# A fast-weight layer whose inputs are made chunk by chunk on the chip, and two expert layers whose transfers wait for single blocks

## The chip, the cores and the metric

The kernel runs on one core of one Trainium2 chip. A core has a matrix engine (TensorE, PE in the profile), a vector engine (VectorE, DVE), a scalar engine (ScalarE, ACT), a general engine (GpSimd, POOL), a sync engine that issues most transfers (SyncE, SP) and 16 DMA engines. Each engine runs its own list of instructions in order, and semaphores order the lists among one another. The metric is the device time of one execution in microseconds (us), lower is better.

## What is computed

The input is x of shape 4 x 1024 x 128. Four layers are added to it one after the other, each on the layer-normalised x:

```python
x = x + fast_weights(layernorm(x))      # qkv_w, norms, lr_proj, w0, w1, w2
x = x + experts(layernorm(x))           # 8 experts, 2 per token, capacity 1.25
x = x + causal_attention(layernorm(x))  # 16 heads of 8
x = x + experts(layernorm(x))
```

The first layer, cut to what matters:

```python
q, k, v = split(h @ qkv_w.T)            # 4 heads of 32
q, k = l2_normalize(rms_norm(q, q_norm_w)), l2_normalize(rms_norm(k, k_norm_w))
lr = softplus(h @ lr_proj_w.T + lr_proj_b + BASE_LR_INV)   # 3 rates per head
for each chunk of 256 tokens, one after the other:
    o = W1 (silu(W0 q) * (W2 q))
    sg = silu(W0 k); hidden = sg * (W2 k); dhid = W1' v
    dw1 = sum(v * hidden * l1); dw0 = sum(dgba * k * l0); dw2 = sum(dhid * sg * k * l2)
    W0, W1, W2 = renorm(W + newton_schulz5(dw))            # five matrix steps
```

An expert layer takes for each token its two best experts, drops tokens beyond an expert's capacity of 640, and adds g * u @ down with g = silu(x @ gate) and u = x @ up, weighted by the token's two shares.

## The kernel before, in words

The program has five stages, with a barrier of all engines between them: `fast_weight_inputs` (L34), `fast_weight_stage`, `expert_stage` for moe1, `causal_attention_stage`, `expert_stage` for moe2.

`fast_weight_inputs` goes over the 4 batches, each 1024 tokens as 8 tiles of 128. For a batch VectorE takes the statistics of the rows (L248, L251) and normalises them (L260) with roots from GpSimd (L137); TensorE turns them (L213) and multiplies them by q, k, v and rate weights, 396 columns, into four banks of PSUM (L225); ScalarE copies these out (L175) and squares them (L181, L185); VectorE scales q and k (L269), sums squares (L271, L275), and makes the rates and the factor of each head (L277 to L318) and normalises the heads (L320); GpSimd multiplies k, v and k by the rates (L153). The results go to two arrays in DRAM: `tok` (the three rated products, tokens on partitions) and `turned` (q, k and v, features on partitions). Each is made for all 4 chunks before the next stage starts.

`fast_weight_stage` loops over the 4 chunks of 256 tokens, all 4 batches at once. At a chunk's start SyncE loads `Tkv`, `tok` and `Tq` from DRAM. The state is turned on TensorE (`turn_state`, L553, L556) and laid out by ScalarE and VectorE (`distribute`, L503 to L508 and L681, L683). Then come the backward pass (L572, L573), the gradients (L585) and five Newton steps for three weight groups g. A step on TensorE: three products of Y with itself (L638), three products of A with itself (L645), and three updates (L654, L612); VectorE makes A from the first (L704), a scaled copy T (L709), and M from the second and T (L713); ScalarE copies X and Y for the next step (L532, L534). The queries of the batches stand at fixed places: batch 0 ahead of the steps, batches 1 and 2 inside steps 1 and 3, batch 3 behind the steps (`query`, L598; `output`, L605). The last chunk has queries only. Order inside an engine is the order of the code; the Fori loops of this stage run over the chunks.

`expert_stage` sorts the tokens into 16 lists: 8 experts for the first choice and 8 for the second, each of 640 slots in 5 tiles, worked as two blocks of 3 and 2 tiles (PER = 2). GpSimd writes rows to their slots with indirect transfers (L963): 32 for the first choice at the start, 32 for the second in 8 groups of four between the lists. SyncE loads the slots of a list into one of six buffers (RING = 6, L918) and stores the results of each block (L926). GpSimd fetches the results back to token order (L972), again 32 for the first choice in 8 groups during lists 8 to 15 and 32 for the second after them, and VectorE adds them with their shares (L1246). `y_done` counts the blocks whose result ScalarE has copied out (L1006). The rules that the change touches are these lines of SyncE and of GpSimd:

```python
def load(i):
    if i % EXPERTS == 0:
        sp.wait_ge(slots_written[i // EXPERTS], TILE_COUNT * 16)
    if i >= RING:
        sp.wait_ge(t_psum, (i - RING + 1) * PER)
```

## Time and profile before

| | us |
|---|---|
| median of 3 runs | 1720.27 (1719.85 to 1721.71) |
| profiled execution | 1718.21 |
| its span in the trace | 1716.4 |
| stage 1, `fast_weight_inputs` | 0 to 130.3 |
| stage 2, `fast_weight_stage` | 130.3 to 510.5 |
| stage 3, moe1 | 510.5 to 763.4 |
| stage 4, attention | 763.4 to 1465.0 |
| stage 5, moe2 | 1465.0 to 1716.4 |
| busy over the span: PE, DVE, ACT, POOL | 1201.3, 955.1, 659.6, 535.0 |

The profile is of one execution, so a duration read from it belongs to 1718.21, not to the median. Busy shares over the whole span mix five stages with different limits; the questions here are asked of single stages and single waits. In a timeline row the part in square brackets is how long the engine had been idle before the row, and the instruction or transfer that ended the wait. "PEclk" is the mean clock that TensorE was granted, as a share of full speed.

### The profile page before, as it was taken

What the parts mean: (1) busy time and instruction counts of PE and PEld (TensorE: products, weight loads), DVE (VectorE), ACT (ScalarE), POOL (GpSimd) and SP (SyncE); (2) the same over time, 40 slices, a digit from 0 to 9 for tenths busy, and PEclk for the clock granted to TensorE, in tenths of its full rate; (3) what the DMA queues carried; (4) which work ended last, traced back from release to release, by engine and by line L of the source; (5) the groups of instructions that cost most, each with busy time, mean ns of one, the idle gap of its engine ahead of it and who ended that gap; (6) DMA issues with size and microseconds to landing.
All of it is one profiled execution on the core that took longest, in us unless ns stands there. A gap on an engine that the chain in (4) does not pass through costs nothing. (4 is left out here: it accounts for less than half of the span.)

```text
span 1716.4 us, 26875 instructions
## 1 busy us (share of the span) xinstructions
PE 1201.3 (70%) x9321; PEld 821.4 (48%) x9406; DVE 955.1 (56%) x2142; ACT 659.6 (38%) x1085; POOL 535.0 (31%) x593
## 2 busy tenths in 40 slices
PE   4534976968744398503799998999899998329770
PEld 2322865947634398502244444444444443329770
DVE  5865555555517343425777766667677670643352
ACT  4542222222201153202166655765576666104330
POOL 2434004040224554753015002400240000264466
PEclk9656988988865598755699999999999999559885
DMA  1439211011021225240000001001000100213533
GB/s 46 153 148 371 119 38 61 0 37 61 13 57 49 86 76 158 78 121 2 11 19 8 14 13 40 7 7 44 8 7 7 33 6 1 69 54 110 146 87 92
DMA packets 111650, 105.50 MB, mean 61 GB/s; under 512 B 9264, under 2 KB 95664, under 8 KB 110640
## 3 DMA queue, kind: packets, MB, share of 16 engines
q1 hardware_dynamic: 100224, 85.63, 15.6%
q0 software_dynamic: 8192, 16.79, 3.4%
q10 hardware_dynamic: 3120, 1.57, 0.3%
q8 instruction: 70, 1.15, 0.3%
q14 instruction: 44, 0.36, 0.1%
HBM read 49.17 MB, written 50.59 MB: 58 GB/s over the span
## 5 line engine op out<-in xcount | busy, mean ns | idle before, releaser
L1819 DVE TENSOR_REDUCE att_mx<-att_ps 128x1 f32<-128x512 f32 (+3 forms) x608 | 383.3, 659 | 160.0 <-PE att_ps L1709 114.1
L1587 ACT ACTIVATE att_prob<-att_ps 128x1024 f32<-128x1024 f32 (+3 forms) x384 | 297.6, 810 | 205.8 <-PE att_ps L1721 144.8
L1706 PE MATMUL att_ps<-att_kT,att_q1T 128*128 128x512 bf16 (+3 forms) x713 | 220.7, 338 | 35.9 <-DVE att_mx L1819 13.9
L1718 PE MATMUL att_ps<-att_q2T,att_kT 128*128 128x512 bf16 (+3 forms) x738 | 187.9, 328 | 3.2 <-ACT att_prob L1587 1.2
L1706 PEld LDWEIGHTS att_ps<-att_kT,att_q1T 128*128 128x128 bf16 x768 | 74.3, 98 | 199.4 <-DVE att_mx L1819 147.2
L1732 PE MATMUL att_pso<-att_prob,att_v 128*32 128x512 f32 (+3 forms) x1536 | 163.9, 499 | 1.3 <-issue 1.3
L963 POOL DMA_INDIRECT slots<-moe_rows,moe_place_i x128 | 123.1, 962 | 108.9 <-ACT moe_ys L1006 44.6
L972 POOL DMA_INDIRECT moe_fetched<-results,moe_fetch_i x128 | 129.6, 1012 | 83.4 <-issue 34.7
L1238 DVE TENSOR_TENSOR moe_hid<-moe_gated,moe_ps_u 128x256 f32<-128x256 f32 (+1 forms) x128 | 62.1, 485 | 140.7 <-ACT moe_gated L1016 140.7
L1482 POOL CAST att_qm_rows<-att_nm 128x32 bf16<-128x32 f32 x48 | 15.6, 324 | 371.5 <-DVE att_nm L1828 367.3
L1721 PE MATMUL att_ps<-att_mask,att_identb 128*128 128x128 bf16 x512 | 102.2, 221 | 1.5 <-ACT att_prob L1587 0.8
L1709 PE MATMUL att_ps<-att_mask,att_identb 128*128 128x128 bf16 x512 | 99.8, 223 | 2.7 <-DVE att_mx L1819 2.1
L1718 PEld LDWEIGHTS att_ps<-att_q2T,att_kT 128*128 128x128 bf16 x768 | 71.9, 98 | 49.9 <-ACT att_prob L1587 12.5
L1016 ACT ACTIVATE moe_gated<-moe_ps_g 128x256 f32<-128x256 f32 (+1 forms) x128 | 56.0, 438 | 82.2 <-PE moe_ps_u L1085 82.2
L1095 PE MATMUL moe_ps_y<-expert_wd,moe_hid 128*128 128x128 f32 x640 | 82.1, 276 | 0.0
L1095 PEld LDWEIGHTS moe_ps_y<-expert_wd,moe_hid 128*128 128x128 f32 x640 | 79.2, 193 | 0.0
L461 POOL TENSOR_TENSOR fw_wn<-fw_ssq,fw_half 128x20 f32<-128x20 f32 x3 | 10.6, 3532 | 200.9 <-DVE fw_ssq L676 200.9
L1246 DVE SCALAR_TENSOR_TENSOR moe_xb<-moe_fetched,moe_share,moe_xb 128x128 f32<-128x128 f32 x128 | 34.6, 345 | 67.8 <-DMA moe_fetched<-results,moe_fetch_i 67.8
L1072 PE MATMUL moe_ps_t<-moe_ident,moe_xs 128*128 128x128 f32 x160 | 30.0, 291 | 56.8 <-DMA moe_xs<-slots 56.8
L704 DVE TENSOR_TENSOR fw_A<-fw_banks,fw_block_ones 128x512 f32<-128x512 f32 x45 | 31.1, 691 | 62.7 <-PE fw_banks L638 62.7
L1034 PE MATMUL moe_ps_t<-moe_ident,moe_rows 128*128 128x128 f32 x64 | 15.7, 427 | 61.2 <-DVE moe_rows L1125 61.2
L513 ACT ACTIVATE fw_qth<-fw_banks 128x512 f32<-128x512 f32 x16 | 9.6, 597 | 126.8 <-PE fw_banks L598 126.8
...
## 6 DMA issues: line engine op xcount, KB each, us to landing
...
```

Of the source, the lines that this page charges most:

```text
L963: pool.indirect_dma_start(slots, bass.IndirectOffsetOnAxis(ap=place_i[b][:, j, k:k + 1], axis=0), rows[:, b * tiles + j], None).then_inc(s ...
L972: pool.indirect_dma_start(fetched[k][:, b * tiles + j], None, results[k], bass.IndirectOffsetOnAxis(ap=fetch_i[b][:, j, k:k + 1], axis=0)) ...
L1016: nc.scalar.activation(gated[k][:, 0:size], ps_g[k][:, 0:size], ACT.Silu).then_inc(silu_done, 1)
L1095: last = nc.tensor.matmul(ps_y[n % 2][:, j], hid[n % 2][k][:, j * P:(j + 1) * P], wd[:, e, k], start=(k == 0), stop=(k == 1))
L1238: nc.vector.tensor_tensor(hid[n % 2][k][:, 0:size], gated[k][:, 0:size], ps_u[k][:, 0:size], ALU.mult).then_inc(hid_done, 1)
L1587: nc.scalar.activation(prob[(2 * n + pair) % 4][:, :, 0:size], ps2[pair][:, :, 0:size], ACT.Exp, scale=SCORE_SCALE).then_inc(exp_done, 1)
L1706: last = nc.tensor.matmul(out, q1T[t % 2][:, j * P:(j + 1) * P], kT[t][h + k][:, 512 * c:512 * c + size], start=True, stop=not diagonal)
L1709: last = nc.tensor.matmul(out[:, size - P:size], identb[:], mask[:, 0], start=False, stop=True)
L1718: last = nc.tensor.matmul(ps2[pair][:, h, 0:size], kT[t][2 * pair + h][:, i * P:(i + 1) * P], q2T[t % 2][:, first:first + size], start=Tru ...
L1721: last = nc.tensor.matmul(ps2[pair][:, h, 0:P], identb[:], mask[:, 1], start=False, stop=True)
L1732: last = nc.tensor.matmul(pso[32 * h:32 * h + 32, first:512], v1[:, i * HEADS + QUAD * t + h, :], prob[(2 * n + h // 2) % 4][:, h % 2, 0:5 ...
L1819: nc.vector.reduce_max(mx[:, c, j, h:h + g], ps1[unit % 2][:, 0:g * size].rearrange("p (g n) -> p g n", g=g), AX.X).then_inc(max_done, 1)
```

## The change

There are three parts.

First, the stage `fast_weight_inputs` is gone, with its two DRAM arrays. `fast_weight_stage` makes the inputs of chunk 0 at its start, and those of chunk c + 1 inside the Newton steps of chunk c: the rows are turned after the gradients, projected in step 0 (four tiles on either side of the second products, in two banks that the queries also use), summed on VectorE after steps 0 and 1, made into rates and factors after steps 2 and 3, and turned in steps 2 (v) and 4 (k, then q). The scaling of q and k by the norm weights and the normalisation of the heads are GpSimd's now, where VectorE did them; the normalisation of the rows is ScalarE's. `Tq` has two buffers. The Fori loops of the stage are written out.

Second, GpSimd's groups of four indirect transfers (32 transfers in 8 groups, in either half of the lists) waited each for a whole list; now group 1 waits until the first block's input has been split (`lo_done`), groups 2 and 3 for one and two blocks of results, and group g from 4 on for 2(g - 2) blocks.

Third, SyncE's load of list i + 6 stood behind the results of list i; now the loads of lists 8 to 15 stand behind the results of the list three before them, and the loads of lists 6 and 7 where they were.

```diff
-def fast_weight_inputs(nc, x_in, tok_out, t_out, w_in, lr_bias, norm_w, consts):
...
-def fast_weight_stage(nc, x_in, x_out, tok_in, t_in, w_start, consts, expert):
+def fast_weight_stage(nc, x_in, x_out, w_in, lr_bias, norm_w, w_start, consts, expert):
...
+            load_rows(0)
...
+            sp.wait_ge(xn_done, 1)
+            load_rows(1)
...
-                wait(sp, dw_psum, c + 1)
-                load_kv(c + 1)
-                load_tok(c + 1)
...
+            for c in range(LAST):
+                if c + 2 <= LAST:
+                    sp.wait_ge(xn_done, c + 2)
+                    load_rows(c + 2)
                 store_x(c)
-                load_q(c + 1)
...
+            def scale_heads(c):
+                pool.wait_ge(raw_done, (c + 1) * CT)
...
+                nc.gpsimd.tensor_tensor(raw[:, :, 0:2 * D], raw[:, :, 0:2 * D], nw[:].unsqueeze(1).broadcast_to([P, CT, 2 * D]), ALU.mult).then_inc(qk_scaled, 1)
...
+            def normalize_heads(c):
+                pool.wait_ge(factor_done, c + 1)
...
+                nc.gpsimd.tensor_tensor(heads, heads, factor[:].rearrange("p (a k) h -> p a (k h)", k=2).unsqueeze(3).broadcast_to([P, CT, 2 * FW_HEADS, FW_D]),
+                                        ALU.mult).then_inc(heads_done, 1)
...
+            def rated(c):
+                pool.wait_ge(lr_done, c + 1)
...
+                for first, n, i in ((2 * D, 2, 1), (D, 0, 0), (D, 1, 2)):
...
+                    last = nc.gpsimd.tensor_tensor(tok[:, :, n * D:(n + 1) * D].rearrange("p a (h d) -> p a h d", d=FW_D),
+                                                   raw[:, :, first:first + D].rearrange("p a (h d) -> p a h d", d=FW_D), rate, ALU.mult)
+                last.then_inc(tok_done, 1)
...
+            rsqrt(0)
...
+            scale_heads(0)
+            normalize_heads(0)
+            rated(0)
+            rsqrt(1)
...
+                scale_heads(c + 1)
+                normalize_heads(c + 1)
+                if c + 1 < LAST:
+                    rated(c + 1)
+                    rsqrt(c + 2)
...
+            def copy_projections(c):
+                for a in range(CT):
+                    act.wait_ge(w_psum, c * CT + a + 1)
+                    nc.scalar.activation(raw[:, a], banks[:, SPARE + a % 2, 0:W], ACT.Copy)
+                    nc.scalar.activation(squares[:, a], banks[:, SPARE + a % 2, 0:2 * D], ACT.Square).then_inc(raw_done, 1)
...
+            normalize(0)
+            copy_xt(0)
+            copy_projections(0)
+            act.wait_ge(setup, SETUP)
+            square_heads(0)
+            exponential(0)
+            roots(0)
+            logarithm(0)
+            copy_turned(0, 2, 0)
+            copy_turned(0, 1, 2)
+            copy_turned(0, 0, 4)
+            normalize(1)
...
+                    if it == 0:
+                        copy_projections(c + 1)
...
+                    if it == 1:
+                        square_heads(c + 1)
+                        if c + 1 < LAST:
+                            exponential(c + 1)
+                    if it == 2:
+                        if c + 1 < LAST:
+                            copy_turned(c + 1, 2, turns(c))
+                        roots(c + 1)
+                        if c + 1 < LAST:
+                            logarithm(c + 1)
+                    if it == 4:
+                        if c + 1 < LAST:
+                            copy_turned(c + 1, 1, turns(c) + 2)
+                        copy_turned(c + 1, 0, turns(c) + (4 if c + 1 < LAST else 0))
                 query_tanh(c, BATCH - 1)
...
+            def project(c, tiles):
+                for a in tiles:
+                    if a >= 2:
+                        pe.wait_ge(raw_done, c * CT + a - 1)
+                    nc.tensor.matmul(banks[:, SPARE + a % 2, 0:W], xT[:, a * P:(a + 1) * P], w[:], start=True, stop=True).then_inc(w_psum, 1)
...
+            turn_rows(0)
+            pe.wait_ge(xt_done, 2)
+            project(0, range(CT))
+            pe.wait_ge(setup, SETUP)
+            pe.wait_ge(raw_done, CT)
+            turn(0, 2)
+            turn_state(0)
+            pe.wait_ge(heads_done, 1)
+            pe.wait_ge(t_done, 2)
+            turn(0, 1)
+            pe.wait_ge(t_done, 4)
...
+                turn_rows(c + 1)
...
+                    if it == 0:
+                        pe.wait_ge(o_done, c * BATCH + 1)
+                        project(c + 1, range(4))
+                    if it == 1:
+                        pe.wait_ge(raw_done, (c + 2) * CT)
+                    if it == 2 and c + 1 < LAST:
+                        pe.wait_ge(o_done, c * BATCH + 2)
+                        turn(c + 1, 2)
+                    if it == 3 and c + 1 < LAST:
+                        pe.wait_ge(t_done, turns(c) + 2)
...
+                    if it == 4:
+                        pe.wait_ge(o_done, c * BATCH + 3)
+                        pe.wait_ge(heads_done, c + 2)
+                        if c + 1 < LAST:
+                            turn(c + 1, 1)
+                            pe.wait_ge(t_done, turns(c) + 4)
...
+                    if it == 0:
+                        project(c + 1, range(4, CT))
...
+            def sums_of_rows(c):
+                dve.wait_ge(raw_done, (c + 1) * CT)
...
+                    nc.vector.tensor_tensor(z[:], raw[:, :, 3 * D:W], bias[:].unsqueeze(1).broadcast_to([P, CT, L]), ALU.add)
...
+                    nc.vector.scalar_tensor_tensor(za[:], z[:], -1.0, z[:], ALU.mult, ALU.max).then_inc(z_done, 1)
...
+                nc.vector.reduce_sum(ms[:], squares.rearrange("p a (k d) -> p (a k) d", d=D), AX.X).then_inc(raw_sums, 1)
...
+            sums_of_rows(0)
+            sums_of_heads(0)
+            one_and_u(0)
+            factors(0)
+            rates(0)
+            statistics(1)
...
+                    if it == 0:
+                        sums_of_rows(c + 1)
+                    if it == 1:
+                        sums_of_heads(c + 1)
+                        if c + 2 <= LAST:
+                            statistics(c + 2, range(4))
+                    if it == 2:
+                        if c + 1 < LAST:
+                            one_and_u(c + 1)
+                        factors(c + 1)
+                    if it == 3:
+                        if c + 1 < LAST:
+                            rates(c + 1)
+                        if c + 2 <= LAST:
+                            statistics(c + 2, range(4, CT))
...
-                if i + RING < LISTS:
-                    load(i + RING)
+                ahead = RING if i + RING < EXPERTS else 3
+                if i + ahead < LISTS and (ahead == RING or i + ahead >= EXPERTS):
+                    load(i + ahead)
...
+            GROUP_OF = 4
+            def behind_lists(first_list, group):
+                if group == 1:
+                    pool.wait_ge(lo_done, first_list * PER + 1)
+                if group > 1:
+                    pool.wait_ge(y_done, first_list * PER + (group - 1 if group < 4 else 2 * (group - 2)))
...
-                        if k == 1 and j % 4 == 0 and 2 * b + j // 4 >= 1:
-                            pool.wait_ge(y_done, (2 * b + j // 4) * PER)
+                        if k == 1 and j % GROUP_OF == 0:
+                            behind_lists(0, 2 * b + j // GROUP_OF)
...
-                        if k == 0 and j % 4 == 0 and 2 * b + j // 4 >= 1:
-                            pool.wait_ge(y_done, (EXPERTS + 2 * b + j // 4) * PER)
+                        if k == 0 and j % GROUP_OF == 0:
+                            behind_lists(EXPERTS, 2 * b + j // GROUP_OF)
```

Three places in the order of the instructions follow. The first is TensorE in the first Newton step of the first chunk. `fw_banks` is PSUM, `fw_Y` and `fw_A` the step's matrices. Before:

```order
L638 MATMUL fw_banks<-fw_Y 128x128 x4
L406 REGISTER_ALU
L638 MATMUL fw_banks<-fw_Y 128x128 x4
L645 MATMUL fw_banks<-fw_A 128x128 x12
L654 MATMUL fw_banks<-fw_X,fw_M 128x64 x4
```

After, where `fw_w` are the projection weights, `fw_arena` holds the turned rows, and `fw_thirds` holds A, T and M:

```order
L513 MATMUL fw_banks<-fw_Y 128x128 [waits fw_xy_done]
L513 MATMUL fw_banks<-fw_Y 128x128 x3
L394 MATMUL fw_banks<-fw_w,fw_arena 128x396 [waits fw_o_done]
L394 MATMUL fw_banks<-fw_w,fw_arena 128x396
L394 MATMUL fw_banks<-fw_w,fw_arena 128x396 [waits fw_raw_done] x2
L537 MATMUL fw_banks<-fw_thirds 128x128 [waits fw_a_done]
L537 MATMUL fw_banks<-fw_thirds 128x128 x3
...
L394 MATMUL fw_banks<-fw_w,fw_arena 128x396 [waits fw_raw_done] x4
L548 MATMUL fw_banks<-fw_X,fw_thirds 128x64 [waits fw_m_done]
```

Eight projections now stand in the step, four ahead of the second products and four behind them; six of them wait for ScalarE's evictions (`fw_raw_done`).

The second place is VectorE at the end of a step without a query. Before, the first step of the first chunk, with the next step's first operation as the last row:

```order
L709 SCALAR_TENSOR_TENSOR fw_T<-fw_A,fw_eyes 128x512
L713 SCALAR_TENSOR_TENSOR fw_M<-fw_banks,fw_T 128x512 [waits fw_aa_psum]
L703 ISA
L704 TENSOR_TENSOR fw_A<-fw_banks,fw_block_ones 128x512 [waits fw_a_psum]
```

After, the end of step 2, where `fw_y`, `fw_dd` and `fw_one` belong to the rates and `fw_factor` to the heads:

```order
L679 SCALAR_TENSOR_TENSOR fw_thirds<-fw_thirds,fw_eyes 128x512
L683 SCALAR_TENSOR_TENSOR fw_thirds<-fw_banks,fw_thirds 128x512 [waits fw_aa_psum]
L618 TENSOR_SCALAR fw_y<-fw_u 128x96 [waits fw_ln_done,fw_u_done]
L620 TENSOR_SCALAR fw_dd<-fw_y 128x96
L622 TENSOR_SCALAR fw_one<-fw_dd 128x96
...
L598 TENSOR_SCALAR fw_factor<-fw_hn 128x64 [waits fw_heads_done,fw_rms_done,fw_roots_done]
L600 RECIPROCAL fw_factor<-fw_factor 128x64
...
L674 TENSOR_TENSOR fw_thirds<-fw_banks,fw_block_ones 128x512 [waits fw_a_psum] x3
```

Thirteen small operations on 64 or 96 columns now stand between the last M of step 2 and the first A of step 3.

The third place is SyncE in moe1, around the load of the ninth list, which is the one that waits for `moe1_slots_written1`. Before:

```order
L918 DMA moe_xs<-slots 128x5x128 [waits moe1_t_psum]
L926 DMA results<-moe_ys 128x3x128 [waits moe1_y_done]
L926 DMA results<-moe_ys 128x2x128 [waits moe1_y_done]
L918 DMA moe_xs<-slots 128x5x128 [waits moe1_t_psum,moe1_slots_written1]
L926 DMA results<-moe_ys 128x3x128 [waits moe1_y_done]
```

After:

```order
L915 DMA moe_xs<-slots 128x5x128 [waits moe1_t_psum]
L923 DMA results<-moe_ys 128x3x128 [waits moe1_y_done]
L923 DMA results<-moe_ys 128x2x128 [waits moe1_y_done]
L923 DMA results<-moe_ys 128x3x128 [waits moe1_y_done]
L923 DMA results<-moe_ys 128x2x128 [waits moe1_y_done]
L923 DMA results<-moe_ys 128x3x128 [waits moe1_y_done]
L923 DMA results<-moe_ys 128x2x128 [waits moe1_y_done]
L923 DMA results<-moe_ys 128x3x128 [waits moe1_y_done]
L923 DMA results<-moe_ys 128x2x128 [waits moe1_y_done]
L915 DMA moe_xs<-slots 128x5x128 [waits moe1_t_psum,moe1_slots_written1]
```

Between the load of the eighth list and that of the ninth the results of one list stood before, and those of four lists stand now.

## Rows read from the trace of the kernel before

**Rows 1.** Table by stage: stretch, its length, each engine's busy time, clock, DMA.
```profile
core 0: us, PE busy (x) PEld busy (x) DVE busy (x) ACT busy (x) POOL busy (x), PEclk, DMA share, GB/s
0.00:130.30 130.30, 59.56 (x192) 38.99 (x192) 89.48 (x189) 64.29 (x81) 43.55 (x34) 0.71 0.32 116
130.30:510.50 380.20, 278.08 (x2518) 230.70 (x2518) 201.39 (x336) 84.86 (x209) 83.91 (x77) 0.84 0.22 82
```

**Rows 2.** Timeline of stage 1: start, length, engine, line, operation, count, idle before.
```profile
0.99 0.45 SPq L112 DMA_DIRECT2D prep_xb<-in_x  x1
...
5.07 1.65 DVE L248 BATCH_NORM_STATS2 prep_stats<-prep_xb 128x6 f32<-128x128 f32 x8 [5.07 <-DMA prep_xb<-in_x]
...
12.04 1.94 PE L213 MATMUL prep_psT<-prep_ident,prep_xn 128*128 128x128 f32 x8 [12.04 <-DVE prep_xn L260]
...
16.44 8.20 PE L225 MATMUL prep_psW<-prep_w,prep_xT 128*128 128x396 f32 x16 [2.46 <-ACT prep_xT L170]
...
36.27 2.93 PE L225 MATMUL prep_psW<-prep_w,prep_xT 128*128 128x396 f32 x8 [1.02 <-ACT prep_raw L175]
...
39.03 1.04 PE L213 MATMUL prep_psT<-prep_ident,prep_raw 128*128 128x128 f32 x8
```

**Rows 3.** Timeline of two Newton steps of the first chunk, TensorE and VectorE.
```profile
205.84 2.94 PE L638 MATMUL fw_banks<-fw_Y 128*128 128x128 f32 x24
...
216.07 2.94 PE L638 MATMUL fw_banks<-fw_Y 128*128 128x128 f32 x24
...
217.26 0.69 DVE L704 TENSOR_TENSOR fw_A<-fw_banks,fw_block_ones 128x512 f32<-128x512 f32 x1 [3.48 <-PE fw_banks L638]
...
229.59 2.61 PE L638 MATMUL fw_banks<-fw_Y 128*128 128x128 f32 x21
```

**Rows 4.** Timeline at the start of stage 2, distribution and first backward matmul.
```profile
138.60 1.69 ACT L503 ACTIVATE fw_wb<-fw_state 32x256 f32<-32x256 f32 x4 [1.35 <-DVEq L719]
...
143.55 2.05 PE L572 MATMUL fw_banks<-fw_wb,fw_Tkv 128*128 128x512 f32 x2 [2.75 <-DVE fw_w1b L683]
```

**Rows 5.** Groups of stage 1 by line and shape: count, busy us, mean ns.
```profile
L153 POOL TENSOR_TENSOR prep_tok<-prep_qkn,prep_lr 128x1024 f32<-128x1024 f32 x8 | 15.4, 1952 | 19.3 <-DVE prep_qkn L320 19.3
...
L275 DVE TENSOR_REDUCE prep_hs<-prep_qk_sq 128x64 f32<-128x2048 f32 x4 | 9.1, 2267 | 0.4 <-ACT prep_qk_sq L185 0.4
...
L181 ACT ACTIVATE prep_raw_sq<-prep_raw 128x2048 f32<-128x2048 f32 x4 | 7.6, 1911 | 0.3
```

**Rows 6.** Timeline of VectorE's small operations in the fourth batch, first and next.
```profile
106.64 0.20 DVE L277 TENSOR_SCALAR prep_y<-prep_u 128x96 f32<-128x96 f32 x1
...
113.71 2.29 DVE L320 TENSOR_TENSOR prep_qkn<-prep_qk,prep_factor 128x2048 f32<-128x2048 f32 x1
```

**Rows 7.** Timeline of stage 1, VectorE's product without and with GpSimd beside it.
```profile
25.73 2.28 DVE L269 TENSOR_TENSOR prep_qk<-prep_raw,prep_nw 128x2048 f32<-128x2048 f32 x1
...
47.66 3.87 POOL L153 TENSOR_TENSOR prep_tok<-prep_qkn,prep_lr 128x1024 f32<-128x1024 f32 x2 [4.42 <-DVE prep_qkn L320]
...
49.64 4.03 DVE L269 TENSOR_TENSOR prep_qk<-prep_raw,prep_nw 128x2048 f32<-128x2048 f32 x1
```

**Rows 8.** Timeline at the first query of the last chunk, TensorE.
```profile
475.17 3.75 PE L598 MATMUL fw_banks<-fw_Tq,fw_wb 128*128 128x256 f32 x8 [7.19 <-issue]
```

**Rows 9.** Timelines around the ninth list, in moe1 and in moe2.
```profile
651.91 0.90 PE L1072 MATMUL moe_ps_t<-moe_ident,moe_xs 128*128 128x128 f32 x3 [9.71 <-DMA moe_xs<-slots]
...
1590.34 0.96 POOL L963 DMA_INDIRECT slots<-moe_rows,moe_place_i  x1 [1.57 <-ACT moe_ys L1006]
...
1596.66 0.96 POOL L963 DMA_INDIRECT slots<-moe_rows,moe_place_i  x1 [1.58 <-ACT moe_ys L1006]
...
1605.62 0.90 PE L1072 MATMUL moe_ps_t<-moe_ident,moe_xs 128*128 128x128 f32 x3 [9.66 <-DMA moe_xs<-slots]
```

**Rows 10.** The loads of lists in moe1, issue to landing.
```profile
DMA to landing us min/median/max: 2.8/3.9/5.4
```

**Rows 11.** Timeline at the end of moe2, VectorE's sums and GpSimd's fetches.
```profile
1660.08 6.38 DVE L1246 SCALAR_TENSOR_TENSOR moe_xb<-moe_fetched,moe_share,moe_xb 128x128 f32<-128x128 f32 x24
...
1662.34 4.95 POOL L972 DMA_INDIRECT moe_fetched<-results,moe_fetch_i  x1 [0.30 <-issue]
```

932 lines of the change are left out of this document (421 added, 511 removed).

## The prediction

> **What bounds the kernel now.** I read the table by stage first, then the timelines at the places that the change touches. The table [rows 1] shows the two stretches in question. The first (0 to 130.30 us) makes the inputs of the fast-weight layer; no engine is busy there for more than 89.48 of its 130.30 us (VectorE), so it is a chain of waits. The second is the fast-weight layer itself, TensorE 278.08 of 380.20 us. Behind them come an expert layer, the attention, which isn't touched, and another expert layer.
>
> In the timeline of the first stretch [rows 2] the reader is to see one batch walk from engine to engine: rows landed at 5.07, first turn on TensorE at 12.04, projections from 16.44. In the Newton steps the picture is the reverse [rows 3]: a step starts at 205.84, the next at 216.07 and, as that one holds a query, the one after at 229.59; TensorE works almost without a hole, 10.2 and 13.5 us a step. VectorE idles 3.48 us ahead of a step. So work that goes onto TensorE there costs its full time, and small work on other engines up to about 3.5 us a step costs nothing.
>
> **Part 1: the front.** Today the first backward matmul stands at 143.55 [rows 4]. Afterwards it needs only chunk 0's inputs. Its chain, with durations of today's rows:
> - Rows landed: 5.07 for one load today; four loads now, so three more issues of 0.45 [rows 2]: 6.4.
> - To the first turn: 12.04 - 5.07 = 6.97 [rows 2], and two more small GpSimd operations, an estimate of 0.8: 14.2.
> - To the first projection: 16.44 - 12.04 = 4.40: 18.6.
> - Eight projections: 8.20 [rows 2], now over two banks in place of four and with a square beside each copy; between 8.2 and 10.6 (a third more), I take 9.4, and 0.9 for the last copy and square, whose 652 columns are a third of the 2048 that take 1.9 [rows 5]: 28.9.
> - GpSimd scales the heads: twice the 1.95 of its 1024-column product [rows 5], 3.9. Then VectorE's sums of rows, taken like its sums of heads at 2.3, ScalarE's squares 1.9, VectorE's sums of heads 2.3 [rows 5]: 39.3.
> - VectorE's 17 small operations, 113.71 - 106.64 = 7.07 [rows 6], with GpSimd's normalisation of the heads, another 3.9, among them: 50.3.
> - GpSimd's three rated products, 3 x 1.95 = 5.9: 56.2. Then the rsqrt and normalisation of the second chunk's rows, which stand ahead of the state's distribution on GpSimd and ScalarE: the 6.97 above less 1.65 of statistics [rows 2], 5.3: 61.5. From distribution to first backward, 143.55 - 138.60 = 4.95 [rows 4]: 66.4.
>
> Gain 143.5 - 66.4 = 77.1. Bounds: 82 where VectorE's sums and rates lie beside GpSimd's products in place of behind them (2.3 and 1.7) and the projections take 8.2; 72 where they take 10.6 and one more product of 3.9 falls on the path.
>
> **Part 2: the price in the Newton steps.** The next chunk's inputs are now made inside. At the full clock four projections take 2.93 and eight turns 1.04 [rows 2]. With two banks the third must wait for the first's eviction, so I take 3.1 for four. For chunks 1 and 2: step 0, 2 x 3.1 = 6.2; step 1, 0.5, since VectorE's row sums, late behind GpSimd's scaling, then find a query step with room; step 2, one turn, 1.1; between steps 2 and 3, 13 of the 17 small operations on VectorE, 7.07 x 13/17 = 5.4 against 3.48 idle, 1.9; step 4, two turns and between them an eviction of 0.9 (two copies of 512 columns, a quarter of 1.9 each), 3.1. Sum 12.8, twice. The last chunk has no rates and one turn: 7.3. Together +32.9.
>
> What the trace does not show is how GpSimd's long products sit beside Newton's VectorE operations. The nearest rows [rows 7]: a 2048-column product of VectorE takes 2.28 alone and 4.03 when a GpSimd product of two operands runs beside it. From below: TensorE's own time alone, 24 (three times 5.9 of projections, five turns of 1.04, and 1). From above: every GpSimd product, 13.7 us a chunk (7.8 for the last), holds the path in full: 32.9 + 35.1 = 68. I take 32.9, near the lower end, since only one of three kinds of VectorE operation in a step has both operands in SBUF, and keep both ends.
>
> **Part 3: the last chunk's query.** TensorE idles 7.19 ahead of it [rows 8], against 2.75 after the same turn of the state in the first chunk [rows 4]; the excess, 4.4, is the load of Tq, which goes. What is late next is the distribution itself.
>
> **Part 4: the expert layers.** TensorE stands 9.71 and 9.66 us ahead of the ninth list [rows 9], waiting for its load. That load waits on SP for all second-half scatters; the last group of these starts at 1596.66, behind the seventh list's results [rows 9]. The groups are 1596.66 - 1590.34 = 6.32 apart. The change ties the last to the tenth block, two lists earlier: 1584.0; four transfers of 0.96 + 0.30 later, 1589.0, landed by 1590.5 (an estimate). A load lands 3.9 us later, 5.4 at most [rows 10]: 1594.4 to 1595.9, and TensorE comes free at 1605.62 - 9.66 = 1595.96. So the whole gap goes, just. Results of earlier lists no longer stand behind that wait on SP.
>
> At the end a part is given back. Today VectorE's run of 24 sums from 1660.08 to 1666.46 holds one indirect transfer of GpSimd for 4.95 us, to 1667.29 [rows 11]; the second fetches follow 0.30 later. Moved 9.66 forward, and with all 32 sums in one run (32 x 0.266 = 8.5), the run ends at 1658.9, and the held transfer, now the first of the second fetches, ends 0.8 later at 1659.7. The second can start at 1660.0, where today's second (1667.59 + 1.26) moved forward would be 1659.2. So 0.9 is lost: -8.8 a layer, -17.5 for both. Bounds: -26 (third rival) and -14.5, where the ninth list still waits the 1.5 between median and maximum.
>
> **Sum.** -77.1 + 32.9 - 4.4 - 17.5 = -66.1. The profiled execution took 1718.2, so 1652.1; it stands 2.1 under the median of 1720.3, so 1654. With the parts' ends, and up to 40 for the steps, the likeliest case reaches from 1640 to 1668.
>
> **A rule weighed.** The rows [rows 11] say that a run of VectorE operations with two SBUF operands holds GpSimd's transfer. The Trainium skill, "SBUF — State Buffer", section "Who interferes with whom", says that such an operation takes only the read side of the ports that the two engines share, while descriptors need the write side, which it marks as inferred. By that rule the transfer isn't held and the time is that of the third rival; the row of 4.95 against 0.96 elsewhere [rows 9, 11] speaks against it.
>
> **Rivals.**
> 1. *GpSimd's products hold VectorE in every step* (+68 in place of 32.9). For it: [rows 7]. Against it: VectorE's idle time, and that an operation is held only when it comes up behind a product. Time 1654 + 35 = 1689. Chance 0.13.
> 2. *The loads of the second lists come late*, being issued three lists ahead in place of six. For it: 5.4 at most against the 5.4 left in part 4. If each of seven lists waits 1.5, in two layers, +21: 1675. Against it: a list lasts 6.32, and only the ninth is that tight. Chance 0.08.
> 3. *The fetches at the end aren't held*: the transfer of 4.95 waited for something other than VectorE. Then the second fetches start where the last results land, by my estimate 3.2 earlier than today's after the shift, in place of 0.9 later: -4.1 a layer, 1654 - 8 = 1646. Against it: the end of the held transfer follows that of the run [rows 11]. Chance 0.11.
> 4. *Slower: TensorE's clock falls in the Newton steps.* The new waits for evictions and for GpSimd open holes in a stretch that is full today; the granted clock is 0.84 over that stage and 0.71 in the first, where TensorE idles more [rows 1]. At 1.2 in place of 2.4 GHz a step of 10.2 takes twice that. The gain of 66 is used up by the seventh of the 15 steps (7 x 10.2 = 71); with all of them the time is 1654 + 153 = 1807. Against it: the holes I count are about 1 us each in steps of 12 to 17 us. Chance 0.05.
>
> The forecast has 0.63. Changes within 0.2% of the time before, about 3.4 us, can't be told from none. All cases but the fourth are faster: 0.94; the fourth gives slower 0.05, and 0.01 lies between. The range that holds 8 in 10 reaches from 1628 (the likeliest case's lower end with the third rival's 8, and 4 for a front that overlaps better than its bound) to 1692 (the first rival and its neighbourhood).
>
> **What would show it.** First backward matmul near 66 in the new timeline: later than 72 or sooner than 61 means that part 1's chain is wrong. The first Newton step of a chunk some 6 us longer than a plain one, no idle VectorE between steps 2 and 3, all steps at the full clock. No idle time of TensorE above 1 us ahead of the ninth list in either layer. A first transfer of the second fetches that is several us long and ends with VectorE's run. The forecast is wrong if the Newton steps of a chunk grow by over 20 us, or if the ninth list still waits.

## The result, and the profile after

The changed kernel takes 1631.5 us, the median of 8 runs (1627.86 to 1638.21), against 1721.27 of the kernel before, timed beside it (8 runs, 1719.85 to 1723.04). The ratio is 0.948, interval 0.9464 to 0.9496. The forecast was 1654, with a range of 1628 to 1692; the time lies inside that range and 8.5 below the end of the likeliest case's own, 1640.

| | before | after | forecast of the difference |
|---|---|---|---|
| span of the profiled execution | 1716.4 | 1628.3 | -66.1 |
| start to first backward matmul | 143.55 | 64.11 | -77.1 |
| backward pass and gradients: from there (in chunks 1 and 2 from the turn of the state) to the first Newton step | 38.48, 43.84, 43.86 | 37.63, 41.35, 41.41 | 0 (here -5.8) |
| Newton steps: from the first to the turn of the state, three chunks | 65.09, 65.23, 65.83 | 74.91, 74.55, 71.68 | +32.9 (here +25.0) |
| last chunk: turn of the state to the first query | 9.29 | 4.62 | -4.4 |
| moe1, moe2 | 252.9, 251.3 | 241.0, 241.6 | -8.8 each |
| attention | 701.7 | 699.7 | 0 |

The rest, +0.4, lies in the queries of the last chunk. Negative differences are time saved. The table by stage after the change, with the columns of [rows 1], shows the front and the rest of the fast-weight layer.

```profile
0.00:64.11 64.11, 16.68 (x84) 10.13 (x84) 30.91 (x72) 26.99 (x58) 27.32 (x23) 0.76 0.72 263
64.11:446.00 381.89, 303.52 (x2610) 247.07 (x2610) 234.31 (x402) 130.67 (x299) 131.23 (x100) 0.87 0.04 12
```

The front is still a chain of waits: no compute engine is busy for half of its 64.11 us. From the first backward matmul to its end the layer takes 381.89; before it took 367.0 (143.55 [rows 4] to 510.50 [rows 1]). So that stretch is 14.9 longer: 25.0 more in the Newton steps, where three chunks of inputs are now made, less the 5.8 and 4.7 of the table, and the 0.4.

The timeline of the front, all engines, start, length, engine, line, operation, count, and in brackets the idle time before:

```profile
15.42 1.94 PE L387 MATMUL fw_banks<-fw_ident,fw_xn 128*128 128x128 f32 x8 [15.42 <-ACT fw_xn L268]
...
18.04 6.16 PE L394 MATMUL fw_banks<-fw_w,fw_arena 128*128 128x396 f32 x10 [0.69 <-ACT fw_arena L274]
...
28.03 4.58 POOL L195 TENSOR_TENSOR fw_arena<-fw_arena,fw_nw 128x2048 f32<-128x2048 f32 x1 [11.71 <-ACT fw_arena L280]
...
28.32 4.40 DVE L583 SCALAR_TENSOR_TENSOR fw_za<-fw_z 128x96 f32<-128x96 f32 x1
...
32.65 2.27 DVE L586 TENSOR_REDUCE fw_ms<-fw_arena 128x16 f32<-128x2048 f32 x1
...
44.00 3.64 POOL L205 TENSOR_TENSOR fw_arena<-fw_arena,fw_factor 128x2048 f32<-128x2048 f32 x1 [5.74 <-DVE fw_factor L612]
...
48.58 5.76 POOL L215 TENSOR_TENSOR fw_tok<-fw_arena,fw_lr 128x1024 f32<-128x1024 f32 x3 [0.95 <-DVE fw_lr L639]
...
57.19 3.18 ACT L268 ACTIVATE fw_xn<-fw_xb,fw_shift,fw_rstd 128x128 f32<-128x128 f32 x8 [4.24 <-POOL fw_shift L190]
...
64.11 2.08 PE L429 MATMUL fw_banks<-fw_wb,fw_Tkv 128*128 128x512 f32 x2 [11.80 <-ACT fw_w1b L314]
```

The reader is to see the chain of part 1 step by step: first turn at 15.42, projections from 18.04, GpSimd's scaling to 32.6, row sums behind it, the heads' product at 44.00, the rated products to 54.34, the second chunk's normalisation to 60.37. One row is new: `fw_za`, an operation of 96 columns, lasts 4.40 beside GpSimd's product of two operands, and the row sums stand behind it; they last 2.27, as the sums of [rows 5] do.

The five Newton steps of the first chunk, one window each, columns as above:

```profile
101.74:118.23 16.49, 16.09 (x114) 12.22 (x112) 9.71 (x11) 8.61 (x25) 3.71 (x1) 1.00 0.00 1
118.23:131.94 13.71, 13.12 (x115) 12.01 (x113) 13.32 (x19) 5.75 (x12) 3.98 (x3) 1.00 0.00 0
131.94:143.04 11.10, 11.10 (x107) 10.38 (x105) 8.40 (x18) 7.15 (x15) 0.00 (x0) 1.00 0.01 2
143.04:157.30 14.26, 13.11 (x114) 12.00 (x112) 13.07 (x34) 4.95 (x11) 5.06 (x2) 1.00 0.01 2
157.30:176.65 19.35, 12.61 (x107) 11.30 (x105) 12.53 (x23) 6.88 (x17) 11.04 (x8) 0.92 0.00 1
```

Against the steps of before (10.28, 13.53, 10.23, 13.52, 17.53, read as in [rows 3]) they are longer by 6.2, 0.2, 0.9, 0.7 and 1.8. TensorE is busy for all of step 2 and nearly all of step 0. The hole that grew most is in step 3, 1.15 ahead of the query's output where the kernel before had 0.44; the timeline of TensorE, VectorE and GpSimd:

```profile
143.04 2.94 PE L513 MATMUL fw_banks<-fw_Y 128*128 128x128 f32 x24
...
145.02 1.88 DVE L674 TENSOR_TENSOR fw_thirds<-fw_banks,fw_block_ones 128x512 f32<-128x512 f32 x3
145.18 3.64 POOL L205 TENSOR_TENSOR fw_arena<-fw_arena,fw_factor 128x2048 f32<-128x2048 f32 x1 [20.42 <-DVE fw_factor L612]
145.82 1.89 PE L456 MATMUL fw_banks<-fw_Tq,fw_wb 128*128 128x256 f32 x8
146.98 2.38 DVE L679 SCALAR_TENSOR_TENSOR fw_thirds<-fw_thirds,fw_eyes 128x512 f32<-128x512 f32 x1
...
151.54 1.10 PE L463 MATMUL fw_banks<-fw_w1b,fw_prod 128*128 128x64 f32 x8 [1.15 <-DVE fw_prod L659]
```

VectorE starts A at 145.02, 1.98 behind the step, where it was 1.19 in [rows 3]; the query's matmuls stand between the first products and the second, and TensorE doesn't notice. Then T (line 679), which takes 0.68 elsewhere, is held to 2.38 by GpSimd's product, the query's `fw_prod` comes late, and TensorE idles 1.15.

The last chunk's turn of the state and first query, TensorE:

```profile
405.64 1.12 PE L409 MATMUL fw_banks<-fw_ident,fw_state 128*128 128x128 f32 x4 [3.61 <-DVE fw_state L781]
...
410.26 3.75 PE L456 MATMUL fw_banks<-fw_Tq,fw_wb 128*128 128x256 f32 x8 [2.49 <-ACT fw_w1b L314]
```

The idle time before the query is 2.49, where [rows 8] has 7.19, and what ends it is the distribution of the state.

The stretches of the two expert layers that hold the ninth list, after the change:

```profile
577.50:624.30 46.80, 46.80 (x367) 46.80 (x367) 20.20 (x45) 23.75 (x60) 28.67 (x31) 1.00 0.54 143
1518.00:1565.30 47.30, 47.30 (x372) 47.30 (x371) 20.62 (x46) 24.05 (x60) 28.66 (x31) 1.00 0.52 141
```

TensorE is busy without a hole and the granted clock is 1.00 throughout. Of before, the window of the first block behind the gap of [rows 9] in moe1 and that of such a block elsewhere, and the start of the second block behind the gap in moe1 and in moe2:

```profile
651.91:657.20 5.29, 5.29 (x27) 5.29 (x28) 1.36 (x3) 1.15 (x3) 0.00 (x0) 0.55 0.94 272
629.40:632.49 3.09, 3.09 (x29) 3.09 (x28) 1.65 (x4) 1.48 (x4) 1.92 (x2) 1.00 0.07 23
...
657.20 0.38 PE L1072 MATMUL moe_ps_t<-moe_ident,moe_xs 128*128 128x128 f32 x2
...
1610.26 0.38 PE L1072 MATMUL moe_ps_t<-moe_ident,moe_xs 128*128 128x128 f32 x2
```

The block that starts at 651.91 [rows 9] lasts to 657.20, 5.29 at a granted clock of 0.55, and the one at 1605.62 [rows 9] to 1610.26, 4.64 at 0.64; such a block takes 3.09 at 1.00 elsewhere. So the gap cost 2.2 and 1.55 more than its own length.

The end of moe2 after the change, VectorE's sums and GpSimd's fetches:

```profile
1570.94 8.48 DVE L1253 SCALAR_TENSOR_TENSOR moe_xb<-moe_fetched,moe_share,moe_xb 128x128 f32<-128x128 f32 x32
1575.34 4.89 POOL L979 DMA_INDIRECT moe_fetched<-results,moe_fetch_i  x1 [8.13 <-DMA results<-moe_ys]
1580.54 0.94 POOL L979 DMA_INDIRECT moe_fetched<-results,moe_fetch_i  x1 [0.31 <-issue]
```

The run of 32 sums ends at 1579.42, the held transfer 0.8 later at 1580.23, as in [rows 11]; it is now the first of the second fetches.

### The profile page after: what moved, and what is told of

It reads as the page before. It is cut to its first block and busy times, and to the rows that moved or that the text cites. A ratio compares the mean times of both kernels' runs of the same rounds, so it can differ in the third digit from the quotient of the medians.

```text
span 1628.3 us, 26239 instructions
## 1 busy us (share of the span) xinstructions
PE 1181.2 (73%) x9305; PEld 804.8 (49%) x9390; DVE 928.9 (57%) x2091; ACT 668.2 (41%) x1151; POOL 565.6 (35%) x606
## 5 line engine op out<-in xcount | busy, mean ns | idle before, releaser
L1692 PE MATMUL att_psm<-att_ident,att_xn 128*128 128x128 f32 x32 | 6.0, 318 | 74.1 <-POOL att_xn L1475 72.9
L1728 PEld LDWEIGHTS att_ps<-att_mask,att_identb 128*128 128x128 bf16 x512 | 51.1, 100 | 12.4 <-issue 1.5
L1716 PEld LDWEIGHTS att_ps<-att_mask,att_identb 128*128 128x128 bf16 x512 | 50.9, 99 | 3.4
```

What stands on the lines that cost most here:

```text
L1716: last = nc.tensor.matmul(out[:, size - P:size], identb[:], mask[:, 0], start=False, stop=True)
L1728: last = nc.tensor.matmul(ps2[pair][:, h, 0:P], identb[:], mask[:, 1], start=False, stop=True)
```

## The experiments

All are edits of the changed kernel but `b_turns`, which is one of the kernel before. Times are medians; the ratio is to the kernel before, timed beside them (medians 1722.43 to 1723.52).

| kernel | us (lowest to highest) | ratio, interval |
|---|---|---|
| x_moe_old | 1652.94 (1650.4 to 1659.5) | 0.9599, 0.9571 to 0.9626 |
| x_groups_old | 1652.87 (1650.4 to 1658.8) | 0.9601, 0.9577 to 0.9626 |
| x_ahead_old | 1631.5 (1627.6 to 1635.7) | 0.9475, 0.9449 to 0.95 |
| b_turns | 1717.24 (1712.8 to 1721.3) | 0.9967, 0.9954 to 0.998 |
| x_norm_late | 1626.41 (1622.9 to 1634.4) | 0.9444, 0.9404 to 0.9484 |
| x_ms_first | 1635.85 (1630.3 to 1636.5) | 0.9487, 0.9466 to 0.9508 |
| x_light_pool | 1629.83 (1629.2 to 1631.7) | 0.946, 0.9444 to 0.9477 |
| x_early_sums | 1625.64 (1623.3 to 1627.3) | 0.9433, 0.9416 to 0.945 |
| x_split_pool | 1629.83 (1627.7 to 1631.4) | 0.9461, 0.9442 to 0.9481 |
| x_last_pipe | 1618.85 (1611.8 to 1625.2) | 0.9393, 0.9354 to 0.9433 |
| x_best | 1601.58 (1598.7 to 1604.1) | 0.9299, 0.928 to 0.9319 |

### Which part of the change is worth what in the expert layers

x_moe_old undoes the second and third part; x_groups_old the second alone, in both halves of the lists, of which the first:

```diff
-                        if k == 1 and j % GROUP_OF == 0:
-                            behind_lists(0, 2 * b + j // GROUP_OF)
+                        if k == 1 and j % 4 == 0 and 2 * b + j // 4 >= 1:
+                            pool.wait_ge(y_done, (2 * b + j // 4) * PER)
...
```

x_ahead_old undoes the third alone:

```diff
-                ahead = RING if i + RING < EXPERTS else 3
-                if i + ahead < LISTS and (ahead == RING or i + ahead >= EXPERTS):
-                    load(i + ahead)
+                if i + RING < LISTS:
+                    load(i + RING)
```

> The changed kernel with both expert-layer parts undone (groups behind whole lists, loads of all lists six ahead); the fast-weight part stays. Theory 1 (the two traces): the idle time ahead of the ninth list comes back in both layers, about 9.8 us each, and with it 1.4 to 2.1 us of slower blocks behind it: 1631.5 + 22 = 1653. Theory 2 (the prediction's sum, 8.8 a layer with no clock to recover): 1631.5 + 17.5 = 1649. In either case the ninth list's first turn shows some 9.7 us of idle TensorE ahead of it.

> Only GpSimd's groups go back to whole lists; the loads of lists 8 to 15 stay three ahead. Theory 1: the groups alone closed the hole, since the load of the ninth list waits for the last group's transfers whenever SP comes to it: the whole 22 us come back, 1653. Theory 2: the order on SP did it (the load standing in front of the results of four lists): no hole comes back, 1631 to 1634.

> Only SP's loads go back to six ahead; the groups stay tied to single blocks. Theory 1: the load of the ninth list then holds SP until the last group has landed, about when the seventh list runs, and the results of lists three to six wait behind it; ScalarE's copies need those buffers, so either nothing is lost (buffers enough: 1631 to 1634) or a stall of a few us a layer in the seventh or eighth list (up to 1645). Theory 2: both parts are needed, the hole comes back whole: 1653.

Measured: both kernels with the old groups lose 21.4 against the changed kernel; the one with the old loads loses nothing. x_moe_old has the first part alone, and stands 69.5 below the kernel before. What TensorE waited for ahead of the lists (us in total, times), in x_groups_old, and then in x_ahead_old, which shows the same as the changed kernel:

```profile
  DMA moe_xs<-slots: 57.0, 4
```

```profile
  DMA moe_xs<-slots: 37.6, 2
```

Two of these waits are those for the first list of each layer, 18.6 to 18.9 us each; the other two in x_groups_old, 9.96 and 9.79, are the gaps, back with the old groups. The window that was full above, in x_groups_old:

```profile
577.50:624.30 46.80, 36.84 (x278) 36.84 (x279) 15.13 (x34) 18.18 (x45) 21.41 (x23) 0.89 0.43 121
```

So the groups alone carry the gain, 10.7 a layer, and the loads behind nearer results do neither good nor harm. The layers show it too: 251.5 and 253.7 in x_groups_old, 241.2 and 241.6 in x_ahead_old.

### Why the phase behind the gradients is shorter

In the changed kernel the second chunk's phase from the first backward matmul to the first Newton step takes 36.7, before 39.0. Most of the difference, 2.1, lies between the last matmul of the gradients' norms and the step. The query stands there: 3.76 in the kernel before, 1.97 after. The row of before, and the rows of after, TensorE:

```profile
280.76 3.76 PE L598 MATMUL fw_banks<-fw_Tq,fw_wb 128*128 128x256 f32 x8
```

```profile
206.25 1.72 PE L387 MATMUL fw_banks<-fw_ident,fw_xn 128*128 128x128 f32 x8
...
209.76 1.97 PE L456 MATMUL fw_banks<-fw_Tq,fw_wb 128*128 128x256 f32 x8
```

The granted clock over the two queries is 0.50 and 1.00, that is 1.2 and 2.4 GHz. Just ahead, the change has put the eight turns of the next chunk's rows. b_turns puts eight turns of no use in the same place of the kernel before:

```diff
+                for n in range(2):
+                    for a in range(4):
+                        nc.tensor.transpose(banks[:, 6 + n, a * P:a * P + P], ident[:], ident[:])
```

> The kernel before with eight turns of the identity added on TensorE behind the gradients of each chunk, ahead of its wait for VectorE's sums; nothing reads them. Theory 1: the backward phase of the changed kernel got 2 us a chunk shorter because the turn of the next rows at this place keeps TensorE's clock up, so that the query behind it takes 2.0 in place of 3.8 us: time 3 x 1.8 = 5.4 lower than before, 1716, and queries of 2 us in the trace. Theory 2: the shorter phase comes from the loops being written out: the turns cost nothing or up to 1 us a chunk, 1721 to 1724, queries still 3.8 us.

Measured: 1717.24, faster by 0.33% (interval 0.2 to 0.46%), or 5.2 us. Its profiled execution shows the fast query in the first chunk (first row) and the slow one in the two others (second row is the second chunk's):

```profile
172.61 1.97 PE L598 MATMUL fw_banks<-fw_Tq,fw_wb 128*128 128x256 f32 x8
...
279.73 3.76 PE L598 MATMUL fw_banks<-fw_Tq,fw_wb 128*128 128x256 f32 x8
```

So turns there, though they add work, save time, and behind them the query can meet the high clock; it doesn't always. In the eleven profiled executions of the changed kernel and its variants the stretch from norms to step is 8.5 to 8.6 in 6 of 33 chunks and 10.1 to 11.0 in the others. The whole phase, summed over three chunks, is 116.5 before, 115.4 in b_turns, 111.1 after, and 111.5 to 115.2 in the variants. The query is not all of it: in seven of the eleven executions none of the three queries is fast (3.35 to 3.76), and the phase is still 112.4 to 115.2, 1.3 to 4.1 below that of the kernel before. In x_light_pool, at 112.4, 3.0 of the 4.1 lie ahead of the norms, in the backward pass and the gradients. No run writes the loops out without the turns, so what the second theory of the expectation is worth there stays untested. The direction is settled, the size in one execution is not, and what decides it chunk by chunk stays open.

### The front

x_norm_late moves ScalarE's normalisation of the second chunk's rows behind the copies of the first backward pass, and ScalarE waits for the rated products ahead of the first of these copies:

```diff
-            normalize(1)
...
+                    if c == 0 and b == 0:
+                        act.wait_ge(tok_done, 1)
...
+                if c == 0:
+                    normalize(1)
```

x_ms_first moves VectorE's row sums ahead of the two operations `z` and `za`, in the front and in the steps:

```diff
             def sums_of_rows(c):
                 dve.wait_ge(raw_done, (c + 1) * CT)
+                if c >= 1:
+                    dve.wait_ge(rms_done, c)
+                nc.vector.reduce_sum(ms[:], squares.rearrange("p a (k d) -> p (a k) d", d=D), AX.X).then_inc(raw_sums, 1)
...
-                if c >= 1:
-                    dve.wait_ge(rms_done, c)
-                nc.vector.reduce_sum(ms[:], squares.rearrange("p a (k d) -> p (a k) d", d=D), AX.X).then_inc(raw_sums, 1)
```

> The changed kernel with ScalarE's normalisation of chunk 1's rows moved from ahead of the first distribution to behind the first backward copies (ScalarE waits for the rated products before its first copy in their place). Theory 1 (the front is the chain that the prediction added up, and its last links are GpSimd's three products, the rsqrt and this normalisation): ScalarE is free at 53, so the first backward matmul comes at about 53 + 3.8 = 57 in place of 64.1, and the time is 7 lower, 1624. Theory 2 (rival: the front is bounded by something beside it, as VectorE's or the state's part): the first backward matmul stays within 2 us of 64 and the time at 1630.

> The changed kernel with VectorE's sums of rows ahead of its two small operations on the rates (z and za), in the front and in the steps. Theory 1 (GpSimd's product of two operands holds VectorE's operation of two operands, 4.4 us for one that takes 0.26 alone, and the sums, with one operand, aren't held): the sums run beside the product, ready at 30.5 in place of 34.9; ScalarE's squares then wait for the product alone, 32.7 in place of 35.0, and the first backward matmul comes 2.3 us earlier, 61.8; time 1629. Theory 2: the sums are held as well: 64 and 1631.5.

x_norm_late, first backward matmul and step 3 of the first chunk (the last row is that window):

```profile
56.56 2.08 PE L432 MATMUL fw_banks<-fw_wb,fw_Tkv 128*128 128x512 f32 x2 [4.37 <-ACT fw_w1b L314]
...
145.15 1.10 PE L466 MATMUL fw_banks<-fw_w1b,fw_prod 128*128 128x64 f32 x8 [1.16 <-DVE fw_prod L662]
...
136.64:154.29 17.65, 16.49 (x114) 14.75 (x112) 13.09 (x34) 4.96 (x11) 8.44 (x4) 0.79 0.00 1
```

x_ms_first, the row sums beside GpSimd's product, and steps 3 and 4 of the first chunk:

```profile
27.64 2.29 DVE L580 TENSOR_REDUCE fw_ms<-fw_arena 128x16 f32<-128x2048 f32 x1 [14.36 <-ACT fw_arena L280]
27.68 4.52 POOL L195 TENSOR_TENSOR fw_arena<-fw_arena,fw_nw 128x2048 f32<-128x2048 f32 x1 [10.76 <-ACT fw_arena L280]
...
141.56:158.92 17.36, 16.20 (x114) 14.52 (x112) 13.08 (x34) 4.96 (x11) 8.15 (x4) 0.80 0.01 1
158.92:179.86 20.94, 14.84 (x107) 13.48 (x105) 12.09 (x23) 6.89 (x17) 7.16 (x6) 0.83 0.00 1
```

Both fronts are shorter as expected: the first backward matmul stands at 56.56 and at 61.36 in place of 64.11. The row sums are not held by GpSimd. The times follow only in part: x_norm_late is 5.1 faster than the changed kernel, with overlapping runs, of 7.5 gained in front; x_ms_first shows nothing of its 2.75, where a gain was expected, and that expectation fell. The windows show what was lost in these executions: behind the 1.16 us hole of step 3 the clock is 0.79 and 0.80, the step takes 17.4 to 17.7 in place of 14.26, and the next 20.6 and 20.9 in place of 19.35. The hole is in the changed kernel too, where the clock stayed at 1.00. Of eight profiled executions with this hole two show the fall. They are also the two whose query ahead of the steps took longest, 3.76 at a granted clock of 0.51 and 0.50 (1.97 to 3.54 in the other six); x_split_pool and x_best, at 3.67 and 3.72 but with a hole of 0.35, show no fall. The hole comes before the fall each time; that it alone brings it is not shown.

### GpSimd's products in the Newton steps

x_light_pool makes GpSimd's products of chunks 1 to 3 on one tile of eight and leaves out the other seven, so the values behind them are not those of the layer. The first of the five products:

```diff
+                n = CT if c == 0 else 1
-                nc.gpsimd.tensor_tensor(raw[:, :, 0:2 * D], raw[:, :, 0:2 * D], nw[:].unsqueeze(1).broadcast_to([P, CT, 2 * D]), ALU.mult).then_inc(qk_scaled, 1)
+                nc.gpsimd.tensor_tensor(raw[:, 0:n, 0:2 * D], raw[:, 0:n, 0:2 * D], nw[:].unsqueeze(1).broadcast_to([P, n, 2 * D]), ALU.mult).then_inc(qk_scaled, 1)
...
```

x_split_pool keeps the work and cuts the normalisation of the heads into four:

```diff
-                heads = raw[:, :, 0:2 * D].rearrange("p a (k d) -> p a k d", d=FW_D)
+                for a in range(0, CT, 2):
+                    heads = raw[:, a:a + 2, 0:2 * D].rearrange("p a (k d) -> p a k d", d=FW_D)
...
```

> The changed kernel with GpSimd's five products in the Newton steps done on one tile of the eight (chunks 1 to 3 are then wrong; everything that waits for them stays). Theory 1 (the steps pay TensorE's own time and the products lie beside it): at most 2 us lower, 1629.5 to 1631.5, steps of 16.4, 13.6, 11.1, 13.6 and 19.2 us as now, within 0.7. Theory 2 (the products hold the path somewhere): 5 us or more lower, under 1626.5, and a step that gets shorter by over 1.5 us.

> The changed kernel with GpSimd's normalisation of the heads done in four products of a quarter each. Theory 1 (in step 3 this product of 3.6 us holds VectorE's scaled copy, TensorE then idles 0.8 to 1.2 us ahead of the output, and in some executions its clock falls behind that hole): the copy is held for 1 us at most in place of 1.7, the hole is under 0.5, steps 3 take 13.5 to 13.7 in place of 14.3 and never 17; time 1 to 3 lower, 1628.5 to 1630.5, with a smaller spread of the runs than 1627.9 to 1638.2. Theory 2 (the held copy isn't what TensorE waits for): the hole and step 3 stay as they are.

x_light_pool's first chunk has steps of 16.5, 13.46, 11.1, 13.47 and 19.34: with an eighth of GpSimd's work the Newton steps of the first chunk are 1.0 shorter, those of the second 0.7, and those of the third as long as they were. `za`, which takes 4.42 in step 1 of the changed kernel, takes 0.63 beside the short product:

```profile
113.69 0.80 POOL L196 TENSOR_TENSOR fw_arena<-fw_arena,fw_nw 128x256 f32<-128x256 f32 x1 [19.75 <-ACT fw_arena L283]
113.98 0.63 DVE L586 SCALAR_TENSOR_TENSOR fw_za<-fw_z 128x96 f32<-128x96 f32 x1
```

In x_split_pool the same step 3, timeline and window:

```profile
145.11 4.51 POOL L206 TENSOR_TENSOR fw_arena<-fw_arena,fw_factor 128x512 f32<-128x512 f32 x4 [20.41 <-DVE fw_factor L614]
146.92 0.79 DVE L681 SCALAR_TENSOR_TENSOR fw_thirds<-fw_thirds,fw_eyes 128x512 f32<-128x512 f32 x1
...
150.69 1.10 PE L465 MATMUL fw_banks<-fw_w1b,fw_prod 128*128 128x64 f32 x8 [0.35 <-DVE fw_prod L661]
...
142.98:156.45 13.47, 13.12 (x115) 12.01 (x113) 11.49 (x34) 4.95 (x11) 5.93 (x5) 1.00 0.01 1
```

VectorE's T is held by one short product only, 0.79 for 2.38, though GpSimd's four take 4.51 together where the one took 3.64; the hole is 0.35 for 1.15, and the step is that of before to 0.05. So the products do hold VectorE, and the path of the steps pays 1.7 us in all for it, by x_light_pool's steps. Both medians are just 1.7 below the changed kernel's; by itself that is too little for these runs to tell from none.

### The sums at the end of an expert layer

x_early_sums takes the sums of three quarters of the first fetches between the last lists' blocks:

```diff
+                early = {22: (0, 0), 23: (0, 1), 24: (1, 0), 25: (1, 1), 27: (2, 0), 28: (2, 1)}
+                if n in early:
...
+                        nc.vector.scalar_tensor_tensor(xb[:, t], fetched[0][:, t], share[:, t, 0:1], xb[:, t], ALU.mult, ALU.add)
...
```

> The changed kernel with three quarters of VectorE's first-choice sums done between the last lists in place of behind them, in both expert layers. Theory 1 (VectorE's run of 32 sums holds GpSimd's first transfer of the second fetches, 4.9 us long in the changed kernel): the run at the end has 8 sums and is over before that transfer starts, the transfer takes 1 us, and the end comes 3.9 us earlier in each layer: 1631.5 - 7.8 = 1623.7. Theory 2 (the transfer waits for something else, as the landing of the last results): it stays near 4.9 us and the time at 1631 or, if the sums delay the lists, up to 1636.

```profile
1571.80 2.18 DVE L1262 SCALAR_TENSOR_TENSOR moe_xb<-moe_fetched,moe_share,moe_xb 128x128 f32<-128x128 f32 x8
1576.20 0.94 POOL L979 DMA_INDIRECT moe_fetched<-results,moe_fetch_i  x1 [7.90 <-DMA results<-moe_ys]
```

The run of 8 sums ends ahead of the transfer, which now takes 0.94. The time is 5.9 lower than the changed kernel's, a little under what was expected; the layers are 2.5 and 3.6 shorter. So what stretched the transfer to 4.89 was the run of sums. The Trainium skill, "SBUF — State Buffer", section "Who interferes with whom", infers that a VectorE `tensor_tensor` with both inputs in SBUF leaves descriptor making alone; the sums here are `scalar_tensor_tensor` operations with such inputs. The transfer as a whole was not left alone here, 4.89 beside the run and 0.94 without it. Whether it was held in writing its descriptors, against that inference, or in reading its list of indices, these runs don't separate.

### What is left in the last chunk, and all of it together

x_last_pipe gives the last chunk's queries two pairs of banks in turn:

```diff
-                    pe.wait_ge(o_done, c * BATCH + b)
+                    pe.wait_ge(o_done, c * BATCH + (max(b - 1, 0) if c == LAST else b))
+                first = 4 if c == LAST and b % 2 else 6
...
-                        last = nc.tensor.matmul(banks[:, 6 + g, CHUNK * k:CHUNK * (k + 1)], wb[:, b, g, P * k:P * k + P], Tq[c % 2][:, b, :], start=True, stop=True)
+                        last = nc.tensor.matmul(banks[:, first + g, CHUNK * k:CHUNK * (k + 1)], wb[:, b, g, P * k:P * k + P], Tq[c % 2][:, b, :], start=True, stop=True)
...
```

> The changed kernel with the last chunk's four queries in two pairs of banks, each query issued ahead of the output of the one before. Theory 1 (that phase, 35.8 us, is a serial chain of query 3.8, tanh 0.6, product 1.4, output 2 and sum, at half the clock since TensorE waits in every link): the links of two batches overlap, the phase takes 18 to 24 us, and the time is 12 to 18 lower, 1613.5 to 1619.5. Theory 2 (TensorE at half clock is busy for most of it: four times 3.8 + 2): no more than the tanh and the product go, 2 us a batch: 1623.5.

The window from the last chunk's first query to the end of the stage, in the changed kernel and then in x_last_pipe:

```profile
410.26:446.00 35.74, 21.11 (x64) 15.65 (x64) 7.21 (x12) 2.39 (x4) 10.16 (x19) 0.60 0.08 23
```

```profile
413.20:435.50 22.30, 14.96 (x64) 12.65 (x64) 6.92 (x12) 2.39 (x4) 10.24 (x19) 0.73 0.14 38
```

The stretch is 13.4 shorter, as expected. TensorE has the same 64 matmuls, but spends 14.96 on them for 21.11; they stand closer together, and the granted clock of the stretch is 0.73 for 0.60.

x_best has the edits of x_norm_late, x_ms_first, x_early_sums, x_split_pool and x_last_pipe; ScalarE's part of it, for one:

```diff
-            normalize(1)
...
-                nc.scalar.activation(qth[:], banks[:, 6], ACT.Tanh, scale=0.5).then_inc(qth_done, 1)
+                nc.scalar.activation(arena[:, 0] if odd else qth[:], banks[:, 4 if odd else 6], ACT.Tanh, scale=0.5).then_inc(qth_done, 1)
...
```

> All of it together: later normalisation, sums of rows first, early sums in the expert layers, overlapping last queries, split normalisation of the heads. If the parts add up: 1631.5 - 7 - 2.4 - 6 - 14 - 2 = 1600. If the expert layers' start or GpSimd's splitting of the expert weights, which ends some 25 us behind the last turn of the state, becomes the end of the first layer once the queries are short: 1603 to 1606.

1601.58: 29.9 below the changed kernel and 7% below the one before, near the 1600 that the expected parts add up to; that sum counts 2.4 for x_ms_first, which the run of that edit alone didn't show. The first backward matmul stands at 53.93. In its profile no step of the first chunk falls behind: the five take 16.6, 13.5, 11.1, 13.5 and 19.3.

## Why the prediction was right or wrong

The direction and the range held; the sum came out 22 too small, and four terms made most of it. That the range reached low enough is in part luck: its lower end, 1628, was carried from 1640 by the third rival's 8, which did not come, and by 4 for the front, of which 2.3 came. The time got that low by terms that the range did not hold as well, 5.8 behind the gradients and the slower blocks behind the gaps.

**The front** (forecast 77.1, measured 79.4) had the right chain. Forecast against trace: first turn 14.2 and 15.42, first projection 18.6 and 18.04, sums of heads done 39.3 and 39.27, rated products done 56.2 and 54.34, second chunk's rows 61.5 and 60.37. Some of that agreement is terms that cancel: the first turn came 1.2 late, the way from it to the first projection took 2.62 and not 4.40, and the product of 2048 columns takes 4.58 and 3.64, not 3.9 twice. The misses were VectorE's last operations for the rates, which lay beside GpSimd's normalisation of the heads (44.00 to 47.64) and not ahead of it, and the distribution, 3.8 where 4.95 was put.

**The price in the Newton steps** (forecast 32.9, measured 25.0) was mis-sized, and the lower bound, TensorE's own time of 24, was the better value. Step 0 is 6.2 as worked out. The 1.9 of small operations between steps 2 and 3 was what they take beyond VectorE's idle time ahead of A, as if a late A were a late step. A came only 0.8 later than before, and step 3 holds a query, whose 1.89 of matmuls stands between the first products and the second and covers that; what that step shows, 0.7, is GpSimd's product: it goes with x_split_pool. In step 4 the 3.1 came out at 1.8: TensorE's busy time grew by 1.6 (10.98 to 12.61), and a hole of 0.74 between the turns took the place of one of 0.52, a wait for M, which VectorE has now made by then.

**GpSimd's long products**, where the bound reached up to 35 more, cost 1.7 in the steps. The first rival named a mechanism that exists (T at 2.38, `za` at 4.40) and a price that it doesn't have, since little on the path came up behind a product: in the first chunk `za` of step 1 and T of step 3.

**The phase behind the gradients** isn't in the sum, so it was put at no change, and it gave 5.8. The step that failed is that the eight turns, moved there, were taken as neutral. In the profiled execution 4.2 of the 5.8 lie between the norms and the step of the second and third chunk, where the query is fast; b_turns shows that turns there save time, by an amount that varies. The rest, and the gain in the executions without a fast query, is measured and not explained.

**The last chunk** gave 4.7 for 4.4.

**The expert layers** gave 11.9 and 9.7, and 10.7 each in the timed comparison with x_groups_old, for 8.8. The gap went whole, and from the last list's start to the layer's end it took 0.6 and 1.0 longer, for the 0.9 of the forecast. Left out was what a gap costs behind itself: 2.2 in moe1 and 1.55 in moe2, the block after it at a clock of 0.55 and 0.64. The second rival, late loads, did not occur. The third fell with x_early_sums: the fetch is held.

**The fourth rival**, the clock in the Newton steps, did not decide, but its mechanism is there: 0.79 and 0.80 over one step in two profiled executions, about 3 us in the step and 1.5 in the next. The remark that holes of 1 us are too short to matter was too sure.

In the sum of the profiled executions: 2.3 too little from the front, 5.8 behind the gradients, 7.9 in the Newton steps, 4.1 in the expert layers, 0.3 in the last chunk's wait less 0.4 in its queries, and 2.0 in the attention, which varies by more than that between executions (696.1 to 702.4 in the runs here): 22.0 of -88.1 against -66.1.
